# Down projection by shared weights beside ones columns, scaled per sample on VectorE

**Profiler page.** The page is one execution under the profiler, slowest core; times in us unless marked ns, Lnnn a source line. Parts: engine busy times, 40 slices in busy tenths (PEclk is TensorE's granted clock), DMA queues, the critical chain, the costliest instruction groups (busy, mean ns, idle before and its releaser), DMA issues.

```text
span 462.5 us, 10671 instructions
## 1 busy us (share of the span) xinstructions
PE 393.4 (85%) x4444; PEld 235.3 (51%) x4444; DVE 339.4 (73%) x634; ACT 232.1 (50%) x340; POOL 178.3 (39%) x143
## 2 busy tenths in 40 slices
PE   5999787778789879987998799879887888899984
PEld 4698456445445545454545454545454445634532
DVE  1447759877996689778977887588748768986774
ACT  1011145883864668456854586467647657503010
POOL 3002999663134134413441334133513452344231
PEclk9999975869999999999999999999999999989996
DMA  6738999987668185827773656252536041423011
GB/s 226 300 106 212 260 261 304 255 229 239 134 184 240 68 221 149 233 88 192 179 211 109 175 151 174 102 137 96 145 130 161 28 136 47 120 69 91 1 46 45
DMA packets 93127, 72.34 MB, mean 156 GB/s; under 512 B 71443, under 2 KB 78679, under 8 KB 92695
## 3 DMA queue, kind: packets, MB, share of 16 engines
q1 hardware_dynamic: 88503, 54.07, 42.6%
q0 software_dynamic: 3424, 11.54, 7.6%
q10 hardware_dynamic: 1152, 6.05, 4.0%
HBM read 50.37 MB, written 21.27 MB: 155 GB/s over the span
## 4 chain that ended last, share of the span: by engine, by line
PE 54%; DVE 26%; issue 9%; ACT 6%; POOL 3%; DMA 1%; SPq 0%; DVEq 0%; POOLq 0%; ACTq 0%
PE ph L837 16%; PE pp L794 5%; PE ph L846 5%; PE ph L794 4%; PE pp L855 3%; PE pk L732 2%; DVE h L1751 2%; PE pk L837 1%; PE pp L865 1%; DVE xn L1855 1%; DVE hid L1785 1%; DVE stats L1801 1%; PE pp L1063 1%; DVE stats L1759 1%; PE pp L846 1%
## 5 line engine op out<-in xcount | busy, mean ns | idle before, releaser
L523 POOL TENSOR_TENSOR demod<-demod,neghalf 128x32 f32<-128x32 f32 x8 | 44.9, 5670 | 39.0 <-DVE demod L1584 39.0
L1271 ACT ACTIVATE bd<-kc,own 128x512 f32<-128x512 f32 x62 | 40.3, 717 | 0.0
L1260 ACT ACTIVATE bd<-kc,own 128x512 f32<-128x512 f32 x50 | 32.0, 720 | 0.0
L802 PE MATMUL pk<-ident,osb 128*128 128x128 f32 x128 | 21.2, 290 | 8.7 <-DVE osb L1663 4.9
L837 PE MATMUL ph<-tT,w 128*128 128x512 f32 x56 | 27.5, 636 | 1.0 <-DVE tT L1756 0.7
L846 PE MATMUL ph<-w,hid 128*128 128x256 f32 x112 | 27.9, 392 | 0.0
L837 PE MATMUL ph<-x2T,w 128*128 128x512 f32 x56 | 25.8, 604 | 0.0
L837 PE MATMUL ph<-hnT,w 128*128 128x512 f32 x56 | 25.7, 601 | 0.0
L560 POOL TENSOR_TENSOR attnT<-attnT,style 128x1024 f32<-128x1024 f32 x6 | 11.6, 1938 | 36.3 <-DMA attnT<-av_dram 36.3
L837 PE MATMUL ph<-xnT,w 128*128 128x512 f32 x56 | 25.2, 592 | 0.0
L794 PE MATMUL pp<-xT,kwT 128*128 128x512 f32 x48 | 22.2, 605 | 2.8 <-DVE xT L1702 2.8
(11 more groups left out here) (342 smaller groups left out, 946.9 us busy)
## 6 DMA issues: line engine op xcount, KB each, us to landing
up_gb<-up_dram SPq DMA_DIRECT2D x10, 512.0 KB, 8.6
xin<-in_x SPq DMA_DIRECT2D x8, 512.0 KB, 5.2
kt<-k_dram SPq DMA_DIRECT2D x8, 512.0 KB, 5.0
vt<-v_dram SPq DMA_DIRECT2D x16, 256.0 KB, 4.5
x1r<-x_dram SPq DMA_DIRECT2D x8, 512.0 KB, 7.5
av_dram<-av SPq DMA_DIRECT2D x8, 512.0 KB, 4.1
attnT<-av_dram SPq DMA_DIRECT2D x8, 512.0 KB, 4.0
down_gb<-down_dram SPq DMA_DIRECT2D x7, 512.0 KB, 6.0
```

The costliest lines, as they stand in the source:

```text
L523: gp.tensor_tensor(q, q, neghalf[:, 0:4 * CB].rearrange("p (l a b) -> p l a b", l=2, a=2), ALU.pow).then_inc(gs_dem, 1)
L802: ins = tr(pk[:, o:o + 128], osb[:, h, 128 * i:128 * i + 128], ident[:, :])
L1260: fn(kb[:, h, :, 16 * b:16 * b + 16], kc[:, h, :, :], ACT.Copy, scale=own4[:, 0, b:b + 1]).then_inc(s, 1)
L1271: fn(vb[:, h, :, 16 * b:16 * b + 16], vc[:, h, :, :], ACT.Copy, scale=own4[:, 1, b:b + 1]).then_inc(s, 1)
```

**Starting point.**

| what | before |
|---|---|
| time, median of 3 (lowest, highest) | 464.28 us (463.31, 465.48) |
| the profiled execution: its own time, span | 464.3 us, 462.5 us |
| TensorE busy | 393.4 us, 85% |
| VectorE busy | 339.4 us, 73% |
| ScalarE, GpSimd busy | 232.1 us, 178.3 us |
| chain that ended last: TensorE, VectorE, issue | 54%, 26%, 9% |
| mean granted clock, 35 to 80 us; 80 to 130; 130 to 330 | 0.81; 0.90; 1.00 |

**Reference program.**

```python
def _L0_cond_ref(hidden_states, conditions, down_project, down_gamma, down_beta, up_project, up_gamma, up_beta):
    dg = conditions @ down_gamma
    db = conditions @ down_beta
    ...
    w_down = down_project[None, :, :] * dg[:, None, :] + db[:, None, :]
    down = jnp.einsum('bsd,bdh->bsh', hidden_states, w_down)
    act = jax.nn.relu(down)
    ...
```

**Modification.** The weights become one tile for all samples: the projection in columns 0 to 63 and ones in columns 64 to 127. Two matmuls of 512 columns give x @ down_project on partitions 0 to 63 and the feature sums of x on partitions 64 to 127. `down_gb` now holds dg on the upper and db on the lower partitions, one column a sample; VectorE multiplies the result by it into `dn`. Two matmuls with stacked identities (`batch_eye`) add the two halves and put four samples on each half of the partitions, as before. Building weights by chunk, the broadcast loads and the store of the rows go. At the start one matmul replaces eight, and two small ones with their copy go. ReLU in a step moves behind the tanh.

```diff
-            for b in range(CB):
-                ins = mm(pk[:, 128 * b:128 * b + 128], condT[:, b:b + 1].to_broadcast([128, 128]), xnT[:, 0, 192:320],
-                         start=(b % 4 == 0), stop=(b % 4 == 3), skip_group_check=True)
-            ins.then_inc(ps_dgb, 1)
+            mm(pk[:, 0:B], xnT[:, 0, 192:320], condT, start=True, stop=True).then_inc(ps_dgb, 1)
...
-            mm(ph[0:B, 0:64], condT, dgam, start=True, stop=True)
-            mm(ph[0:B, 64:128], condT, dbet, start=True, stop=True)
...
             def down(c, x):
 
-                after(pe, w_d, c)
-                for i in range(4):
-                    for k in range(2):
-                        for r in range(2):
-                            q = 4 * r + i
-                            ins = mm(P0[64 * r:64 * r + 64, S * i:S * i + S], w_down[:, k, H0 * q:H0 * q + H0],
-                                     x[:, k, S * q:S * q + S], start=(i == 0 and k == 0), stop=(i == 3 and k == 1),
-                                     skip_group_check=True)
+                for k in range(2):
+                    ins = mm(P0, down_w[:, k, :], x[:, k, :], start=(k == 0), stop=(k == 1))
                 ins.then_inc(p_down, 1)
+
+            def down_sums(c):
+
+                after(pe, v_dn, c)
+                for r in range(2):
+                    ins = mm(P0[64 * r:64 * r + 64, 0:256], batch_eye[:, :], dn[:, 256 * r:256 * r + 256], start=True,
+                             stop=True, skip_group_check=True)
+                ins.then_inc(p_act, 1)
...
                 down(0, xT)
                 first_factor(2)
+                down_sums(0)
                 up(0)
...
                 down(1, xT_1)
                 demod_sums()
+                down_sums(1)
...
                 down(2, xT)
                 networks_hidden()
                 after(pe, v_kx, 1)
+                down_sums(2)
                 up(2)
...
                     scores(0, p_s0)
+                if a is not None and a > 2:
+                    down_sums(a)
...
-                if a is not None and a > 2:
-                    after(act, p_down, a)
-                    fn(act0[:, :], P0[:, 0:N // 2], ACT.Relu).then_inc(a_act0, 1)
                 if e is not None:
                     after(act, p_hid, e)
                     fn(th[:, :, :], halves(ph[:, :]), ACT.Tanh, scale=0.5).then_inc(a_th, 1)
+                if a is not None and a > 2:
+                    after(act, p_act, a)
+                    fn(act0[:, :], P0[:, 0:N // 2], ACT.Relu).then_inc(a_act0, 1)
...
-            def sample_down(c):
-
-                after(ve_, d_dgb, c - 1, 16)
-                after(ve_, p_down, c - 1)
-                settled(ve_)
-                ordered(tt(w_down[:, :, :].rearrange("p k (b h) -> p k b h", h=H0),
-                                 down_proj[:, :, :].unsqueeze(2).to_broadcast([128, 2, CB, H0]), by_sample(down_gb[:, 0, :]),
-                                 ALU.mult))
-                tt(w_down[:, :, :].rearrange("p k (b h) -> p k b h", h=H0),
-                                 w_down[:, :, :].rearrange("p k (b h) -> p k b h", h=H0), by_sample(down_gb[:, 1, :]),
-                                 ALU.add).then_inc(w_d, 1)
+            def down_scaled(c):
+
+                after(ve_, p_down, c)
+                after(ve_, p_act, c - 1)
+                tt(by_batch(dn[:, :]), by_batch(P0), per_batch(down_gb, 128, c), ALU.mult).then_inc(v_dn, 1)
...
                     sample_up(a)
-                    if 3 < a < NC - 1:
-                        sample_down(a + 1)
+                    down_scaled(a)
                 if d is not None and first(d):
                     table_rows()
...
-                if a == 3:
-                    sample_down(4)
...
-                    sample_down(3)
```

More of the change, by code:

```diff
@@ L58, in build @@
         ones3 = sb("ones3", [3, 128], BF16)
-        down_proj = sb("down_proj", [128, 2, H0])
+        down_w = sb("down_w", [128, 2, 2 * H0])
+        down_gb = sb("down_gb", [128, B])
+        dn = sb("dn", [128, N])
         up_proj = sb("up_proj", [128, D])
-        down_gb = sb("down_gb", [128, 2, CB * H0])
-        w_down = sb("w_down", [128, 2, CB * H0])
         up_gb = sb("up_gb", [128, 2, CB // 2 * D])
@@ L152, in build @@
         es_f32 = flat(es[:, :, :])
-        cond_rows = es_f32[0:B, 0:2 * H0 + 2 * D]
+        cond_rows = es_f32[0:B, 0:2 * D]
         mw2 = {"mem": tmp_o[:, 0, :].rearrange("p (k j) -> p k j", k=2),
@@ L179, in build @@
         av_dram = nc.dram_tensor("av_dram", [NH, HD, CB, S], F32, kind="Internal").ap()
-        down_dram = nc.dram_tensor("down_dram", [2, B, H0], F32, kind="Internal").ap()
         up_dram = nc.dram_tensor("up_dram", [2, B, D], F32, kind="Internal").ap()
@@ L217, in build @@
         p_ht = sem("p_ht"); a_osb1 = sem("a_osb1"); p_back1 = sem("p_back1"); v_hn = sem("v_hn")
-        p_hnT = sem("p_hnT"); v_sT = sem("v_sT"); p_hs = sem("p_hs"); v_hT = sem("v_hT"); p_down = sem("p_down")
+        p_hnT = sem("p_hnT"); v_sT = sem("v_sT"); v_hT = sem("v_hT"); p_down = sem("p_down")
         p_hid = sem("p_hid"); a_bk0 = sem("a_bk0")
@@ L224, in build @@
         v_x0 = sem("v_x0"); p_u = sem("p_u"); a_et0 = sem("a_et0"); a_bv0 = sem("a_bv0"); p_av0 = sem("p_av0")
-        v_u1 = sem("v_u1"); a_x2k = sem("a_x2k"); p_v1 = sem("p_v1"); v_o = sem("v_o"); p_hx = sem("p_hx")
+        v_u1 = sem("v_u1"); a_x2k = sem("a_x2k"); p_v1 = sem("p_v1"); v_o = sem("v_o")
         v_ys = sem("v_ys"); p_kx = sem("p_kx"); p_xnT = sem("p_xnT"); a_th = sem("a_th"); d_rows = sem("cond_rows_stored")
-        d_dgb = sem("down_rows_loaded"); d_ugb = sem("up_rows_loaded"); w_d = sem("w_down_built")
+        d_ugb = sem("up_rows_loaded"); v_gb = sem("v_down_gb"); v_dn = sem("v_dn"); p_act = sem("p_act")
         w_u = sem("w_up_built")
@@ L255, in by_batch2 @@
             return ap.rearrange("p a (b s) -> p a b s", s=S)
-        def by_sample(ap):
-            return ap.rearrange("p (b h) -> p b h", h=H0).unsqueeze(1).to_broadcast([128, 2, CB, H0])
         def halves(ap):
@@ L284, in build @@
         row_loads = ((condT, t["condT"]), (dgam, t["dgam"]), (dbet, t["dbet"]), (ugam, t["ugam"]), (ubet, t["ubet"]))
-        proj_loads = ((down_proj[:, :, :], t["down"]), (up_proj[0:H0, :], t["up"]), (up_proj[H0:128, :], t["up"]),
+        proj_loads = ((down_w[:, :, 0:H0], t["down"]), (batch_eye[:, :], t["batch_eye"]), (up_proj[0:H0, :], t["up"]), (up_proj[H0:128, :], t["up"]),
                       (ident[:, :], t["ident"]))
         cond_loads = ((affT[:, 0, :], t["kaffT"]), (affT[:, 1, :], t["oaffT"]), (cols[:, :], t["cols"]))
-        first_loads = ((bdec, t["bdec"]), *((bdec_last[32 * r:32 * r + K1, :], t["bdec_last"]) for r in range(4)),
-                       (batch_eye[:, :], t["batch_eye"]))
+        first_loads = ((bdec, t["bdec"]), *((bdec_last[32 * r:32 * r + K1, :], t["bdec_last"]) for r in range(4)))
         layer_loads = (
@@ L323, in _ @@
                 sp.dma_start(dst, src).then_inc(s_load, 16)
[L325 to L333, removed]
+            sp.wait_ge(as_rows, 2)
+            sp.dma_start(up_dram.rearrange("g b d -> b g d"), cond_rows.rearrange("b (g d) -> b g d", g=2)
                          ).then_inc(d_rows, 16)
[L335 to L338, removed]
+            sp.wait_ge(d_rows, 16)
             after(sp, p_xT, 0)
             sp.dma_start(xin[:, :, :], t["x"][:, NT:2 * NT, :]).then_inc(d_x, 16)
-            sp.wait_ge(s_const, 8)
+            sp.wait_ge(s_const, 9)
             after(sp, p_up, 0)
@@ L346, in _ @@
             sp.dma_start(xin[:, :, :], t["x"][:, 2 * NT:3 * NT, :]).then_inc(d_x, 16)
-            down_rows(2)
             def store_keys(p):
@@ L417, in step @@
                     sp.dma_start(idx_rows[15:24, :], t["m_idx"][0:1, d * N:d * N + N].broadcast_to([9, N])).then_inc(d_idx, 16)
-                if a is not None and 0 < a < NC - 1 and a != 3:
-                    down_rows(a + 1)
                 if p is not None:
@@ L436, in step @@
                                  ).then_inc(d_or, 16)
-                if a == 3:
-                    down_rows(4)
                 if a is not None and a < NC - 1:
@@ L504, in _ @@
             gp.memset(neghalf[:, :], -0.5).then_inc(s_const, 1)
+            gp.memset(down_w[:, :, H0:2 * H0], 1.0).then_inc(s_const, 1)
             gp.memset(ones3[:, :], 1.0).then_inc(s_const, 1)
@@ L511, in _ @@
             gp.memset(u_all[:, :, B * K1:B * K1 + 2], 0.0).then_inc(s_const, 1)
-            gp.wait_ge(s_const, 8)
+            gp.wait_ge(s_const, 9)
             def networks():
@@ L721, in first_factor @@
                 if i == 0:
-                    pe.wait_ge(w_d, 1)
+                    pe.wait_ge(v_gb, 1)
                 if i == 1:
@@ L832, in gain, with hidden @@
                 ins.then_inc(s, 1)
-            def hidden(k0, x, s, start=False, stop=False, bank=ph):
+            def hidden(k0, x, s=None, start=False, stop=False, bank=ph):
                 for o in range(2):
```

(41 more changed lines are left out.)

**Estimate beforehand.** TensorE and VectorE were taken to alternate on the chain that sets the end. Terms 3.0 - 2.0 + 3.5 + 0.4 - 0.9 = +4.0, shaded slightly for fewer broadcasts, gave 467.8 us, range 463.5 to 471.0.

**Effect.** Slower: a run takes 1.9% more time than it did.

| kernel | time, median | ratio to the kernel before, 95% interval |
|---|---|---|
| before | 464.88 us | |
| changed | 473.81 us | 1.0188 (1.0139 to 1.0236) |
| before, second chip | 463.63 us | |
| changed, second chip | 471.91 us | 1.0151 (1.0066 to 1.0235) |

The change makes the kernel slower, by 8.9 us on the first chip and by 8.3 us on the second, where the interval reaches from 3 to 11 us.

What follows compares the result with a forecast made beforehand.

Steps and rivals of the forecast that it cites:

- Leaving out VectorE's weight building gains nothing in steady steps: Steady steps: the next chunk's weights, 2.4 us of VectorE, were built while TensorE ran hidden products, so removal gains nothing.
- 0.75 us more in each of four steady steps, +3.0; the identities are free there: Steady steps: down projection grows from 1.08 to about 1.83 us on the chain; identities fit TensorE's 1.3 us wait.
- -2.0 at the start: Start: eight matmuls (3.78 us) go, one small comes; styles, waiting for bias columns, cannot start before about 17.7 us; -2.0.
- +1.75 each for chunks 0 and 1 of the fill: Fill: 0.75 us longer product, about 0.5 us identities and 0.5 us uncovered ReLU for each chunk, +3.5 in all.
- Chunk 2's ReLU waits about 0.4 us longer: Chunk 2: its ReLU stands ahead of the key turning and waits about 0.4 us longer.
- Step 1, net -0.9: Step 1: chunk 4's weights (1.14 + 1.23 us VectorE) go; chunk 3's scaling delays the table rows about 1.5 us.
- The way to the other side: Whole kernel: TensorE's added fill time disappears into VectorE waits, step 1 gains its full 2.4 us; about 462.5 us.

**Why the prediction was wrong.**

The prediction said 467.8 us, at most 471.0; the kernel took 473.8 us, and 471.9 on a second chip. The direction was right, the sum too small by half or more. Main cause of the loss: the way from a chunk's x to its ReLU became longer on queues that run in order, and stops of TensorE at the ends of instruction pages came on top (a page is what one 16 KB packet of the instruction queue brings, some 260 instructions).

- The product takes 1.72 us of TensorE instead of 1.08. A matmul of that extra length, added to the kernel before, cost 2.8 us (466.7 against 463.3), clear of the noise.
- The scaling, the identities and the ReLU stand uncovered on the chain for chunks 0 to 3. With them left out, the fill took 27.8 us instead of 29.7 at the full clock, and the stretch behind it 55.1 instead of 58.2. The whole kernel took only 1.7 us less (467.6 against 469.25, with overlapping intervals), while the trace lost 4.8 us again at a lower clock (0.90 against 0.96) and two small matmuls stood in the product in place of the identities. So this part is shown by the chain, and its price only roughly.
- The stops at instruction pages vanished when the same instructions were moved by half a page, and the four steady steps then took 189.65 us instead of 191.32. With the stop ahead of them this is 2.5 us in the trace; the totals fell by 2.7 us (471.9 to 469.25), with overlapping intervals.

Of VectorE's 13.7 us of saved work at most 1.4 to 1.8 us came back on the chain.

Step by step:

- *Leaving out VectorE's weight building gains nothing in steady steps.* Held. VectorE worked 3.4 us less in four steady steps, and these became longer.
- *0.75 us more in each of four steady steps, +3.0; the identities are free there.* The second half held: with the scaling and the identities left out the stretch of the steady steps took 189.28 us against 189.63. The first was too large: the product takes 1.72 us, not 1.83, and the hidden product behind it 0.2 us less than before. A step became 0.44 us longer by the chain and 0.52 by the trace without stops (189.65 us against 188.09, three products), so four make about 2 us.
- *-2.0 at the start.* Not borne out. The bias columns landed at 18.35 us and the styles began at 18.40 us. In the kernel before they began at 19.90 us in one trace, but at 18.55 us in another with the same start, where eight instructions ahead of them took 3.58 us instead of 4.69. So the gain was 1.5 us against the one and 0.15 us against the other.
- *+1.75 each for chunks 0 and 1 of the fill, for the longer product, the identities and an uncovered ReLU.* Held: the fill took 29.7 us instead of 26.1, +3.6.
- *Chunk 2's ReLU waits about 0.4 us longer.* Missed: TensorE's queue has 1.56 us of the networks' products between chunk 2's product and its identities. From the scaled keys of chunk 1 to the key turning it was 2.9 us and became 4.1: +1.2. With the identities left out it was 2.9 us again.
- *Step 1, net -0.9: the scaling ahead of the table rows costs 1.5 us, chunk 4's weights give back 2.4.* This step failed. VectorE's queue has chunk 3's scaling ahead of the table rows, and the scaling waits for a product that TensorE begins only after its last table product: 2.6 us later (1.93 + 0.69), not 1.5. With the scaling left out the table rows followed the last table product after 0.03 us, as in the kernel before. The stretch in which chunk 4's weights stood became 1.4 us shorter, or 1.8 without chunk 4's longer product, which lies there too, and not 2.4: from 121.8 us on the chain runs on TensorE there, where VectorE led before. Net +0.8 to +1.2.
- *Not in the sum at all:* the stops at instruction pages, some 2.5 us. The change takes 48 instructions out of each chunk of TensorE's stream, and a page now ends inside the dense scores and values of steps 2, 3 and 4 and just behind those of step 0. The stops were 0.8 to 2.1 us long, and each ended 1.5 to 1.7 us after a packet of instructions had landed. The Trainium skill, "Runtime: NRT & Kernel Launch", section "Instruction fetch mechanics", says that the instruction memory is refilled in 16 KiB blocks of 256 instructions by a DMA queue of the sequencer's own, and that crossing a block is mostly hidden. The trace agrees on the size (0.54 MB in 33 packets). Most crossings were hidden, but not those beside groups of 64 matmul instructions that pass with their weight loads in about a microsecond: there two traces had six stops at eight crossings.

The way to the other side, in which the added time in the fill disappears into waits, was summed slightly wrong: 3.0 - 2.0 - 2.4 on top of 464.3 us gives 462.9 and not 462.5. Nothing else hangs on it.

What stays open: the granted clock between 50 and 145 us differed between traces of the same kernel (0.74 to 0.85 in the third stretch with the hand-off in place), and no run held it fixed, so the stretches up to step 2 cannot be split to the tenth. The loss as a whole is not the clock's: on the second chip, at a granted clock of 0.969, the kernel before took 463.0 and 463.6 us and the changed one 468.2. What fills the 1.5 us between a packet's landing and TensorE's next instruction no trace shows. That the pages arrive late because data transfers fill the DMA engines was not tried.

**What to carry to other kernels.**

Moving work from VectorE to TensorE pays only where VectorE ends a wait; read for each stage which of the two ends last, and place every new hand-off in each engine's order, since what it waits for may be queued behind unrelated work. An edit that removes many small TensorE instructions also moves all later ones against the instruction pages: after such an edit look in the trace for idle time "issue" inside a group of equal matmuls, with a packet of the instruction queue beside it. A pad meant to be neutral has to be checked itself, by the granted clock of the stretch behind it.

**What the runs showed of the hardware.**

- A packet of 16 KB on the instruction queue, for some 260 instructions, stands beside each stop: in step 4 TensorE halted 2.08 us between the 62nd and the 63rd of 64 matmul instructions. All six stops ended 1.48 to 1.73 us after the packet had landed. The same page ends brought a stop in one execution and none in another, where TensorE came by 1.37 and 1.40 us after the landing.
- 38 float32 matmuls of 16 columns took 4.55 us, 0.12 us each, and the granted clock was 0.68 on the mean of 18 to 34 us behind them; with 42 of 64 columns in their place the next stretch stayed at 1.00.
- The two matmuls of 512 columns took 1.72 us in a step (0.86 each), and the 16 of 64 columns on two halves of the output 1.08 us (0.07 each): splitting by samples made the old product cheaper than the shared one.
